# One root for the first group's memory, its remaining rows in one transfer, weight sums among fewer dummy products, and the convolution's turn one chunk later

**Profile.** The page is one execution under the profiler, slowest core; times in us unless marked ns, Lnnn a source line. Parts: engine busy times, 40 slices in busy tenths (PEclk is TensorE's granted clock), DMA queues, the critical chain, the costliest instruction groups (busy, mean ns, idle before and its releaser), DMA issues.

```text
span 142.1 us, 2078 instructions; the slowest of 8 cores (139.6 to 142.1 us)
## 1 busy us (share of the span) xinstructions
PE 125.5 (88%) x743; PEld 70.5 (50%) x743; DVE 113.9 (80%) x249; ACT 85.7 (60%) x151; POOL 35.6 (25%) x31
## 2 busy tenths in 40 slices
PE   1000998999999999999999999999999999999992
PEld 1000697544444443344444434444444468888881
DVE  0189879897799974989989999969999899206971
ACT  4007379189999698689246008689999786900000
POOL 5009000499996000000000003000000000099900
PEclk9999999999999999999999999999999999999999
DMA  3998999999999980000001930000000000000464
GB/s 103 235 333 278 339 334 358 339 342 297 344 339 346 316 300 14 0 0 0 0 0 26 192 77 7 0 0 5 0 0 0 0 0 0 5 0 38 183 224 150
DMA packets 9851, 19.62 MB, mean 138 GB/s; under 512 B 4817, under 2 KB 5841, under 8 KB 8946
## 3 DMA queue, kind: packets, MB, share of 16 engines
q1 hardware_dynamic: 9842, 19.50, 43.4%
HBM read 16.35 MB, written 2.10 MB: 130 GB/s over the span
## 4 chain that ended last, share of the span: by engine, by line
PE 74%; ACT 14%; DVE 6%; DMA 4%; issue 0%
PE ph L978 27%; PE ph L991 10%; PE po L991 10%; PE ph L1005 9%; PE po L1005 6%; PE ps L946 5%; DMA consts_chain<-chain_first_rows 4%; ACT w_q L407 4%; ACT h_parts L442 4%; ACT h L446 4%; PE ps L1081 3%; PE ps L1005 2%; DVE bn L539 2%; ACT xt_parts L422 1%; PE po L933 1%; DVE consts_chain L581 1%
## 5 line engine op out<-in xcount | busy, mean ns | idle before, releaser
L978 PE MATMUL ph<-xt_parts,w_q 128*128 128x512 f16 x256 | 56.0, 379 | 0.1
L978 PEld LDWEIGHTS ph<-xt_parts,w_q 128*128 128x128 f16 x256 | 24.8, 98 | 30.2 <-issue 0.5
L369 POOL TENSOR_SCALAR w_q<-w_raw,inv_gamma 128x512 int16<-128x512 f32 x8 | 17.8, 2239 | 12.6 <-DVE inv_gamma L604 12.6
L946 PE MATMUL ps<-ident 128*128 128x256 f16 x45 | 8.7, 350 | 10.9 <-DVE consts_chain L581 10.9
L991 PE MATMUL ph<-w_q,h_parts 128*128 128x512 f16 x64 | 16.4, 379 | 0.0
L991 PE MATMUL po<-w_q,h_parts 128*128 128x512 f16 x64 | 16.4, 379 | 0.0
L442 ACT ACTIVATE h_parts<-ph,b_s 128x512 f16<-128x512 f32 x16 | 11.6, 724 | 5.4 <-PE ph L978 5.4
L655 DVE TENSOR_TENSOR h_parts<-h,h_parts 128x512 f16<-128x512 f32 x16 | 11.1, 698 | 4.4 <-ACT h L446 4.4
L379 POOL TENSOR_TENSOR x_rest<-x_rest,b_all 128x512 f32<-128x512 f32 x4 | 5.0, 1276 | 36.0 <-ACT b_all L520 36.0
L392 ACT ACTIVATE std<-mv,eps 128x4 f32<-128x4 f32 (+2 forms) x6 | 1.8, 304 | 17.3 <-DVE mv L544 17.3
L457 ACT ACTIVATE h_parts<-ph,b_s 128x256 f16<-128x256 f32 (+1 forms) x16 | 9.3, 581 | 4.6 <-PE ph L978 4.6
(11 more groups left out here) (118 smaller groups left out, 211.8 us busy)
## 6 DMA issues: line engine op xcount, KB each, us to landing
w_raw<-w SPq DMA_DIRECT2D x9, 512.0 KB, 12.2
w_raw<-conv_w SPq DMA_DIRECT2D x4, 1024.0 KB, 11.3
w_raw<-w SPq DMA_DIRECT2D x3, 1024.0 KB, 19.5
xs<-memory_rows SPq DMA_DIRECT2D x2, 512.0 KB, 20.3
x_rest<-x_rows SPq DMA_DIRECT2D x2, 512.0 KB, 22.4
out_rows<-consts_chain SPq DMA_DIRECT2D x4, 256.0 KB, 2.1
consts_chain<-chain_rest_rows SPq DMA_DIRECT2D x3, 256.0 KB, 6.9
out_rows<-x_rest SPq DMA_DIRECT2D x3, 256.0 KB, 2.6
```

Source lines behind the costliest of these rows:

```text
L369: nc.gpsimd.tensor_scalar(w1_whole[:, c, :], w1_raw[:, c, :], inv_gamma[:, 0, 1:2], 1.0, ALU.mult, ALU.min).then_inc(w1_pool_rounded, 1)
L946: nc.tensor.matmul(ps[1][:, 0:2 * P], warm[:, 0:P], warm[:, :], start=True, stop=True)
L978: last = nc.tensor.matmul(z_bank(g, c)[:, :], w1_q[:, c, k * P:(k + 1) * P], part[:, k, :], start=(k == 0 and part is xt_hi), stop=(k == C ...
```

**Timings so far.**

| what | value |
|---|---|
| time, median of 3 runs | 142.77 us (142.51 to 144.28) |
| the profiled execution: its time, span of its slowest core (core 1) | 143.94 us, 142.1 us |
| PE, DVE, ACT, POOL busy | 88%, 80%, 60%, 25% of the span |
| share of the chain that ended last | PE 74%, ACT 14%, DVE 6%, DMA 4% |
| transfers into `consts_chain`, issue to landing, min / median / max | 5.8 / 6.4 / 7.2 us |
| issue of the first of them, and of the three others | 0.74 us; 1.20 to about 2.1 us |
| layer 1 of group 0 (L978): first start | 26.00 us |

**Task.**

```python
def _layernorm(x, axis=-1, eps=1e-05): ...          # (x - mean) / sqrt(var + eps)

# memory of a row: a shifted row of layernorm(x); ctx_1024 and a strided convolution fill its ends
x = x + _L0_xattn_ref(ctx_1024, _layernorm(x), conv_w, conv_b, 1024, 1024, 4)
n = _layernorm(x)
Wq = clip(round(W / (mean(abs(W)) + 1e-5)), -1, 1)  # for W1 (2048x512) and W2 (512x2048)
x = x + relu(n @ Wq1.T + b1) @ Wq2.T + b2
```

**Change tried.** The memory of group 0 gets one root and one inverse for its four tiles, where tile 0 had one by itself; the additions and second statistics of all four follow. The three transfers of the remaining chain rows become one, with one semaphore. On TensorE the first three W1 sums stand among the early dummies, the six dummies behind the second root become two, and the W2 sum with the convolution's turn stands behind chunk 12, not 11. The scaling of `b1_s` and the counts of `std_ready` follow suit.

```diff
--- before.py
+++ after.py
@@ -32,7 +32,6 @@
 HALVES = 2
 TH = T // HALVES
 CHAIN_FIRST = 2
-CHAIN_REST = T + 1 - CHAIN_FIRST
 QUARTERS = 4
 QP = P // QUARTERS
 DQ = D // QUARTERS
@@ -58,12 +57,12 @@
 OVER_AT = 8
 SIGN_SIZE = 0.5
 WARM_ROWS = 6
-W1_EARLY_SUMS = 3
+WARM_ROOT = 2
 W1_LAST_SUMS = (3, 4, 5, 7, 6, 8)
 W1_LAST_WARM = (2, 2, 6, 4, 2, 1)
 WARM_FIRST = 4
 W1_FIRST_CUTS = ((0, 1), (1, 2), (2, CD))
-CONV_TURN_AT = 11
+CONV_TURN_AT = 12
 W2_ROUND_AFTER = (13, 15)
 B2_SPREAD_AT = 12
 OVER_PARTS = 3
@@ -100,7 +99,7 @@
         return nc.dram_tensor(name, shape, F32, kind="ExternalInput").ap()
 
     chain_first = given("chain_first_rows", (P, C_ALL + CHAIN_FIRST * D))
-    chain_rest = given("chain_rest_rows", (CHAIN_REST, P, D))
+    chain_rest = given("chain_rest_rows", (P, (T + 1 - CHAIN_FIRST) * D))
     x = given("x_rows", (HALVES, P, TH * D))
     memory = given("memory_rows", (HALVES, P, TH * D))
     windows = given("window_rows", (P, D))
@@ -209,7 +208,7 @@
 
             return ph[(c + 2 * g) % MM1_BANKS]
 
-        chain_loaded = [sem(f"chain_loaded{j}") for j in range(1 + CHAIN_REST)]
+        chain_loaded = [sem(f"chain_loaded{j}") for j in range(2)]
         xs_loaded = [sem(f"xs_loaded{j}") for j in range(HALVES)]
         x_loaded = [sem(f"x_loaded{j}") for j in range(HALVES)]
         w1_loaded = [sem(f"w1_loaded{j}") for j in range(len(W1_PARTS))]
@@ -301,8 +300,7 @@
 
             first = C_ALL + CHAIN_FIRST * D
             sp.dma_start(consts_chain[:, 0:first], chain_first).then_inc(chain_loaded[0], DMA)
-            for j in range(CHAIN_REST):
-                sp.dma_start(chain_rows[:, CHAIN_FIRST + j, :], chain_rest[j]).then_inc(chain_loaded[1 + j], DMA)
+            sp.dma_start(consts_chain[:, first:], chain_rest).then_inc(chain_loaded[1], DMA)
             for j, (f, n) in enumerate(zip(W1_FIRST, W1_PARTS)):
                 load_weights(w1_raw, w1, f, n, w1_loaded[j])
             sp.dma_start(conv_rows[:, :], windows).then_inc(windows_loaded, DMA)
@@ -469,8 +467,7 @@
             act.wait_ge(eps_made, 1)
 
             nc.scalar.activation(std[:, 0, CONV:CONV + 1], eps[:, :], ACT.Sqrt)
-            root(0, 0, 1, 1)
-            root(0, 1, T, T)
+            root(0, 0, T, T)
             for j in range(3):
                 abs_sum_w1(j)
             root(1, 0, T, 2 * T)
@@ -742,33 +739,31 @@
                                                       ALU.add)
 
             dve.wait_ge(chain_loaded[0], DMA)
-            variance(0, 0, stats(0, 0, memory(0, 0)))
+            first = stats(0, 0, memory(0, 0))
             link(nc.vector.tensor_scalar(b1_over[:, :], b1, -B1_CAP, 0.0, ALU.add, ALU.max))
             capped = link(nc.vector.tensor_scalar(b1_s[:, :], b1, B1_CAP, -B1_CAP, ALU.min, ALU.max))
-            inverse_root(0, 0, 1, 1)
-            add_memory(0, 0).then_inc(x1_made, 1)
+            variance(0, 0, first)
             after(capped)
             nc.vector.tensor_scalar(b1_s[:, :], b1_s[:, :], SCALE, None, ALU.mult).then_inc(b1_capped, 1)
+            dve.wait_ge(chain_loaded[1], DMA)
             for t in range(1, T):
-                dve.wait_ge(chain_loaded[t], DMA)
                 made = stats(0, t, memory(0, t))
                 if t > 1:
                     variance(0, t - 1, last)
                 last = made
             variance(0, T - 1, last)
-            dve.wait_ge(x1_made, 1)
-            last = stats(1, 0, x1(0, 0))
-            inverse_root(0, 1, T, 2)
-            for t in range(1, T + 2):
+            inverse_root(0, 0, T, 1)
+            for t in range(T + 2):
                 if t < T:
                     add_memory(0, t).then_inc(x1_made, 1)
-                if 1 < t <= T:
+                if 1 <= t <= T:
                     dve.wait_ge(x1_made, t)
                     made = stats(1, t - 1, x1(0, t - 1))
                 if t > 1:
                     variance(1, t - 2, last)
+                if t > 0:
                     last = made
-            inverse_root(1, 0, T, 3, SCALE)
+            inverse_root(1, 0, T, 2, SCALE)
             for t in range(T):
                 normalise(0, t)
             for t in range(T):
@@ -801,7 +796,7 @@
                     dve.wait_ge(windows_loaded, DMA)
                     variance(0, CONV, stats(0, CONV, conv_rows[:, :]))
                 elif c == 6:
-                    inverse_root(0, CONV, CONV + 1, 4)
+                    inverse_root(0, CONV, CONV + 1, 3)
                     nc.vector.tensor_scalar(conv_rows[:, :], conv_rows[:, :], mv[:, 0, CONV, 0:1],
                                             inv[:, 0, CONV:CONV + 1], ALU.subtract, ALU.mult).then_inc(conv_norm, 1)
                 elif c in (4, 5):
@@ -838,7 +833,7 @@
                 last = made
                 more_w2(1)
             variance(0, 2 * T - 1, last)
-            rest_scales(5)
+            rest_scales(4)
             for t in range(T - 1):
                 add_memory(1, t).then_inc(x1_made, 1)
                 more_w2(1)
@@ -863,7 +858,7 @@
                     more_w2(1)
             variance(1, 2 * T - 1, last)
             memory_means(1)
-            inverse_root(1, T, 2 * T, 6, SCALE)
+            inverse_root(1, T, 2 * T, 5, SCALE)
             normalise(1, 0)
             normalise(1, 1)
             more_w2(1)
@@ -1056,10 +1051,9 @@
             for t in range(1, T):
                 pe.wait_ge(x1_made, t + 1)
                 warm_up(WARM_ROWS)
-            pe.wait_ge(std_ready, 3)
-            warm_up(WARM_ROWS)
-            for j in range(W1_EARLY_SUMS):
-                w1_threshold(j)
+                w1_threshold(t - 1)
+            pe.wait_ge(std_ready, 2)
+            warm_up(WARM_ROOT)
             for t in range(T):
                 turn(t, ph[t])
             for j, count in zip(W1_LAST_SUMS, W1_LAST_WARM):
@@ -1186,7 +1180,7 @@
         chain = x[b][first[share]].transpose(1, 0, 2).reshape(P, (T + 1) * D)
         in_maps.append({
             "chain_first_rows": np.ascontiguousarray(np.concatenate([consts, chain[:, :CHAIN_FIRST * D]], axis=1)),
-            "chain_rest_rows": np.ascontiguousarray(chain.reshape(P, T + 1, D)[:, CHAIN_FIRST:].transpose(1, 0, 2)),
+            "chain_rest_rows": np.ascontiguousarray(chain[:, CHAIN_FIRST * D:]),
             "x_rows": np.ascontiguousarray(tiles(x[b][rest[share]])),
             "memory_rows": np.ascontiguousarray(tiles(mem[rest[share]])),
             "window_rows": win.reshape(P, D),
```

**Outcome.** Run time went up by 1.4%.

The changed kernel takes 145.41 us (median of 6 runs, 144.56 to 146.19) against 144.03 us before over the same rounds (142.51 to 146.19). The ratio is 1.0144, with a 95% interval of 1.0106 to 1.0182: the change makes the kernel slower by about 2.1 us. The ratio is formed from the undisturbed runs alone, and so stands against about 143.35 us (145.41 / 1.0144) and not against the median of all six, 144.03. The profiled execution took 145.79 us, with a span of 144.0 us on core 7.

What follows compares the result with a forecast made beforehand. VectorE's chain sets the pace until about 26 us, then ScalarE paces layer 1 to 47, with TensorE nearly full to the end. Turns +0.1 and convolution's turn -0.25 sum to -0.15 us: 142.6 us, range 141.7 to 143.9.

Steps and rivals of the forecast that it cites:

- time lost ahead of layer 1 counts whole: Before layer 1: a microsecond won or lost there should count almost whole, as TensorE is nearly full behind it.
- the head of the chain: VectorE's first statistics to the second root: additions start 0.5 us earlier, 1.4 lost behind, so the root 0.9 later.
- four additions and four statistics instead of three and three: VectorE ahead of the second root: at 0.71 and 0.66 us each, 1.4 us lost.
- The turns' start: TensorE behind the second root: turns start with the first normalised tile, near 20.05 against 19.97; only 0.1 us lost.
- The rival: TensorE's clock: fewer dummies and an idle microsecond leave layer 1's first chunk slow, about 1.7 us; 144.4 us; slower 0.04.
- The convolution's turn: TensorE's weight load, 0.61 us idle for the W2 sum: a chunk later the wait is gone, 0.25 us won.

**Why the prediction was wrong.**

The prediction forecast 142.6 us, about 0.15 us under the 142.77 then known, with 143.9 as the upper end. The measured median is 145.41, and the ratio 1.0144. About 0.6 us of the distance lies in the kernel before itself, which stands at about 143.35 in that ratio and not at 142.77; the other 2.1 us are the change's. That time lost ahead of layer 1 counts whole was forecast rightly: on the slowest cores layer 1 starts 1.91 us later and the span is 1.9 us longer.

**The main cause.** One root for four tiles was put together with one transfer for three tiles. VectorE had used the time in which the rows were landing; now it waits for all of them and does everything behind that. With both parts, and TensorE's order as before, the kernel took 144.50 us, 1.0099 of the time before (1.0057 to 1.0141); with the root alone 1.0022, with the transfer alone 1.0016. Of the 1.44% lost, this pair makes about 0.99%, or 1.4 us. About half of that comes only from their meeting: the mean span of the eight cores, over all runs compared, grew by 0.33 us with the transfer alone, 0.42 with the root alone and 1.41 with both. When the changed kernel got its three transfers back, the second root came 11.42 us behind the first statistic instead of 12.56, and the ratio fell to 1.0033.

**The step that failed: the head of the chain.** The prediction put the end of the whole transfer at 9.2 us, beside a start of the three statistics at 9.33, and so counted 0.5 us won by the additions. But 9.33 was a time of one core whose first rows had come at 6.53: from the first statistic that start was 2.80 us away, set by VectorE's own work and equal on all eight cores. The one transfer is complete 3.14 to 3.67 us behind the first statistic, mean 3.43. From the first statistic to the first addition after the root it takes 12.94 - 5.94 = 7.00 us on the slowest core of the changed kernel, where before 13.11 - 6.53 = 6.58: 0.4 lost in place of 0.5 won. So the term for this stretch was mis-sized by 0.9 us, as the wait for the whole transfer was put too short. From there to the second root the prediction counted 1.4 us more, for four additions and four statistics instead of three and three; it takes 5.75 - 4.25 = 1.5 more: that term held. Together the second root, counted from the first statistic, came 1.9 us later on these two cores (12.75 against 10.83) and 1.70 later on the mean, not 0.9. The kernel before could start each statistic when its own tile had landed, and the row of three statistics close together at 9.33 hid that these waits had already passed. The Trainium skill (DMA: Bandwidth & Descriptors, "Why a DMA increments its semaphore by 16 and not by 1") says that only the full count means that all data has landed; the trace is in line with it: on core 7 of the changed kernel the one transfer, issued at 1.19 us, landed 8.4 us later, and the first statistic on its rows started at 9.61. With three transfers put back into the changed kernel, one core began its next statistic 0.96 us behind the first, and 1.20 on the mean of the cores.

**The turns' start was forecast rightly, their length was not.** The prediction expected the turns as soon as the first tile is normalised. They start 1.75 us behind the second root on all eight cores, where before it was 2.61 on the slowest; there layer 1 followed the root after 8.64 us, and with turns at the high level it now follows after 7.79 to 7.81. This wins back 0.85 us. The length was taken as 1.94, as on the slowest core before, and on two of eight cores, the slowest among them, it was 3.5 to 3.7.

**The rival was half right.** The prediction named the lower clock as the strongest way to a slower end, at 144.4 us, but placed it in layer 1's first chunk. Layer 1's first 16 products took 3.63 us before and after, the high level in both. The price of 1.7 us for that chunk was not worked out from anything. The low level lay in the turns ahead, and cost 1.5 us there: on cores 2 and 7 the early dummies ran at the low level to the last, and the turns still did. On four other cores the dummies did too, yet the turns ran at the high level, so what set the two cores apart stays open. The Trainium skill (TensorE: Matmul & The Clock Gate, "Part 1: The HAM clock gate") says that the low level is the default and that activity releases it; the dummies here agree, 0.24 us each in the first six and 0.14 in later ones. With six dummies in place of two behind the second root, all turns of the profiled execution took 2.0 to 2.1 us and the ratio was 1.0086 instead of 1.0144. Over all runs the core that ends last lies 1.47 us above the median core in the changed kernel and 0.81 with six dummies, against 0.97 before. That is in line with the low clock on single cores carrying most of what is left of the loss beside the chain, some 0.6 us, but it isn't settled: the intervals of the pair's 1.0099 and of 1.0144 overlap, and with TensorE's order alone, where one core in eight had long turns too, the ratio was 1.0025 with 1 inside the interval.

**The convolution's turn gave about 0.1 us, if anything.** It was to win 0.25 us; no run moved it alone. From the start of layer 1 to the end it takes 116.23 us on the mean before and 116.15 after, and 116.10 and 116.09 on the slowest cores. The weight load's idle 0.61 us was the end of a wait of which TensorE's products felt 0.12, not 0.25: they ended at 46.96 and went on at 47.08. VectorE makes chunk 12's weights right ahead of the W2 sum (operations at 46.67 and 46.87), so the chunk that now comes first waits for the same engine: 0.15 us for its weights, in place of 0.12 for the sum.

**What to carry to other kernels.**

Merging small operations behind one wait is cheap only if nothing useful ran between their inputs' arrivals: read how far from the first arrival the work starts, on every core, and not at which time one core starts it. Two merges that each hide in the other's slack (a transfer in the work, the work in a transfer) have to be priced together; here 0.16% and 0.22%, each within its own noise, became 0.99%. And where dummies keep a clock up ahead of a critical stretch, look at all cores: the metric takes the worst of them.

**What the runs showed of the hardware.**

- The first transfer (544 KB, issued at 0.74 us) released VectorE between 4.35 and 6.53 us on the eight cores of one execution of the kernel before. This spread of 2.2 us goes through to the spans (139.6 to 142.1 us), as from layer 1 on every core takes 116.1 to 116.4 us. What the chain loses is felt almost whole: with one root and one transfer the second root came 1.45 us later behind the first statistic, and the mean span of the cores was 1.41 us longer.
- The granted clock of the records reads 1.00 in a stretch where the same 16 products take 3.54 us that take 2.03 elsewhere, and over the early dummies of 0.24 us ahead of it. Where the level had risen and fell again it reads 0.50. So ahead of the first rise the duration of one and the same instruction (medians of 273 and 421 ns) tells the level, and the column doesn't.
- The level can fall between two pieces of work that follow each other closely: six dummies in 0.83 us, three sums, and then turns of 3.56 us at a granted clock of 0.50, behind an idle stretch of 1.32 us that lay ahead of the dummies.
